# Six second-layer weight chunks split early, and the late low parts moved to VectorE

## What was changed

- Slots: chunk 10 of the first layer goes to a spare slot, which shares its memory with the attention's key, value and transposed-probability tiles. The slots of chunks 2 to 7 then come free for chunks 11 to 16.
- Splits: a table says which chunks are split behind each unit. Units 7, 8 and 9 (long) split two chunks each, units 10, 11 and 12 one, units 13 and 14 none. Six chunks of the second layer (11 to 16) are split by then, where it was four.
- Low parts: chunk 17's up low goes to GpSimd, in the attention. From chunk 19 on, gate low and all down lows from chunk 17 on are made by VectorE, where it was GpSimd. VectorE makes them ahead of the first group (down of 17 to 20) and behind each group's truncation (gate and up of 19, 20, 21, then down of 21); before, its up low came between product and truncation.

```diff
+SPLITS_AT = {3: (4,), 4: (5,), 5: (6,), 6: (7,), 7: (8, 9), 8: (10, 11), 9: (12, 13), 10: (14,), 11: (15,), 12: (16,)}
+SPARE = NS
+SLOTS = [*range(NS), 0, 1, SPARE, *range(2, NS), 0, 1, 2, 3, 4]
 def slot_of(g):
-    return g % NS if g < NI else (g - NI + NS // 2) % NS
+    return SLOTS[g]
...
+        spare_gu = sb("spare_gu", [P, 4 * SEQ], F32R)
+        kT_hi, kT_lo, v_hi, v_lo = (spare_gu[:, q * SEQ:(q + 1) * SEQ] for q in range(4))
...
+        spare_d = sb("spare_d", [P, 2 * D], F32R)
+        pT_hi, pT_lo = (spare_d[:, q * D:(q + 1) * D].rearrange("p (t m) -> p t m", t=TT) for q in range(2))
...
 # GpSimd
-            gate_low(NI + 4)
-            gate_low(NI + 5)
+            gate_low(NI + 6)
+            up_low(NI + 6)
+            gate_low(NI + 7)
             root("att", 0)
-            gate_low(NI + 6)
             root("in3", 0)
-            gate_low(NI + 7)
-            late_down_low(NI + 4)
-            gate_low(NI + 8)
-            late_down_low(NI + 5)
-            gate_low(NI + 9)
-            gate_low(NI + 10)
-            for g in range(NI + 6, NG):
-                late_down_low(g)
             root("ffn1", 0)
...
 # ScalarE (likewise VectorE with up_down_low)
-                if u + 1 < NI + NS // 2:
-                    split_high(u + 1)
+                for g in SPLITS_AT.get(u, ()):
+                    split_high(g)
...
 # ScalarE, behind the attention
-            d_high(NI + 4)
-            gu_high(NI + 6)
+            d_high(NI + 6)
+            d_high(NI + 7)
...
-            gu_high(NI + 7)
-            d_high(NI + 5)
+            d_high(NI + 8)
+            d_high(NI + 9)
...
 # ScalarE, in group j
                 if j < len(LATE):
                     gu_high(LATE[j])
-                else:
-                    d_high(DOWN_BESIDE[j - len(LATE)][0])
+                elif j == len(LATE):
+                    d_high(NG - 1)
...
 # VectorE, in the attention
-            up_low(NI + 4)
             dve.wait_ge(oT_hi_ready, 1)
...
-            up_low(NI + 5)
+            up_low(NI + 7)
...
 # VectorE, ahead of the groups
-            up_low(NI + 6)
+            for g in range(EARLY, NG - 1):      # EARLY = NI + 6
+                down_low(g)
...
 # VectorE, in group j
-                if NI + 7 + j < NG:
-                    up_low(NI + 7 + j)
                 if j >= 2:
                     dve.wait_ge(quant_transposed, j - 1)
                 truncate(n * P, quant[:, j % 2], quant_ready, 1, j)
+                if j < len(LATE):
+                    gate_low(LATE[j])
+                    up_low(LATE[j])
+                elif j == len(LATE):
+                    down_low(NG - 1)
```

More of the change, by code:

```diff
@@ L60 @@
 NGRP = len(GROUPS)
+EARLY = NI + 6
+SPLITS_AT = {3: (4,), 4: (5,), 5: (6,), 6: (7,), 7: (8, 9), 8: (10, 11), 9: (12, 13), 10: (14,), 11: (15,), 12: (16,)}
 LATE = list(range(NI + NS, NG))
-LATE_D = NI + NS // 2
-DOWN_BESIDE = [[NI + 6, NI + 7], [NI + 8, NI + 9], [NI + 10]]
 GRP_OF = {i: j for j, group in enumerate(GROUPS) for i in group}
@@ L153, in build_two_layers @@
         wide_lo = sb("wide_lo", [P, KC * D], F32R)
-        kT_hi = sb("kT_hi", [P, SEQ], F32R)
-        kT_lo = sb("kT_lo", [P, SEQ], F32R)
+        spare_gu = sb("spare_gu", [P, 4 * SEQ], F32R)
+        kT_hi, kT_lo, v_hi, v_lo = (spare_gu[:, q * SEQ:(q + 1) * SEQ] for q in range(4))
         qT_hi = sb("qT_hi", [P, P], F32R)
         qT_lo = sb("qT_lo", [P, P], F32R)
-        v_hi = sb("v_hi", [P, TT * P], F32R)
-        v_lo = sb("v_lo", [P, TT * P], F32R)
         prob = sb("prob", [P, SEQ])
-        pT_hi = sb("pT_hi", [P, TT, P], F32R)
-        pT_lo = sb("pT_lo", [P, TT, P], F32R)
+        spare_d = sb("spare_d", [P, 2 * D], F32R)
+        pT_hi, pT_lo = (spare_d[:, q * D:(q + 1) * D].rearrange("p (t m) -> p t m", t=TT) for q in range(2))
         oT_hi = sb("oT_hi", [P, P], F32R)
@@ L219, in build_two_layers @@
             "in_shift_ready neg_mean_ready mean_own_ready att_centred silu1_scale_ready")
-        late_d_lo_ready, eps_mix_ready = sems("late_d_lo_ready eps_mix_ready")
+        eps_mix_ready = sem("eps_mix_ready")
         y_ready, transposed, xT_hi_ready, xT_lo_ready = sems("y_ready transposed xT_hi_ready xT_lo_ready")
@@ L255, in wqkv, with gu_parts @@
             return w[:, (3 * k + a) * P:3 * (k + 1) * P]
+        def gu_parts(g):
+            s = slot_of(g)
+            if s == SPARE:
+                return (spare_gu[:, 0:2 * SEQ].rearrange("p (a k m) -> p a k m", a=2, k=KC),
+                        spare_gu[:, 2 * SEQ:].rearrange("p (a k m) -> p a k m", a=2, k=KC))
+            return wgu_hi[:, s], wgu_lo[:, s]
         def down_parts(g):
+            if slot_of(g) == SPARE:
+                return spare_d[:, 0:D], spare_d[:, D:]
             if g < NI + NS:
@@ L311, in wait_d_split @@
         def wait_d_split(eng, g):
-            if g < LATE_D:
-                eng.wait_ge(d_lo_ready, g + 1)
-            else:
-                eng.wait_ge(late_d_lo_ready, g - LATE_D + 1)
+            eng.wait_ge(d_lo_ready, g + 1)
         def before_in_slot(g):
@@ L410, in gate_low @@
             def gate_low(g):
-                r, s = raw_place(g)[0], slot_of(g)
+                r, (hi, lo) = raw_place(g)[0], gu_parts(g)
                 pool.wait_ge(gu_hi_ready, g + 1)
-                G.tensor_tensor(wgu_lo[:, s, 0].rearrange("p k m -> p (k m)"), raw_gu[:, r, 0:KC * P],
-                                f32(wgu_hi[:, s, 0].rearrange("p k m -> p (k m)")),
+                G.tensor_tensor(lo[:, 0].rearrange("p k m -> p (k m)"), raw_gu[:, r, 0:KC * P],
+                                f32(hi[:, 0].rearrange("p k m -> p (k m)")),
                                 ALU.subtract).then_inc(gate_lo_ready, 1)
             def up_low(g):
-                r, s = raw_place(g)[0], slot_of(g)
+                r, (hi, lo) = raw_place(g)[0], gu_parts(g)
                 pool.wait_ge(gu_hi_ready, g + 1)
-                G.tensor_tensor(wgu_lo[:, s, 1].rearrange("p k m -> p (k m)"), raw_gu[:, r, KC * P:],
-                                f32(wgu_hi[:, s, 1].rearrange("p k m -> p (k m)")),
+                if g == NI + 6:
+                    pool.wait_ge(up_lo_ready, g)
+                G.tensor_tensor(lo[:, 1].rearrange("p k m -> p (k m)"), raw_gu[:, r, KC * P:],
+                                f32(hi[:, 1].rearrange("p k m -> p (k m)")),
                                 ALU.subtract).then_inc(up_lo_ready, 1)
@@ L444, in _ @@
             set_bias_row.calls = 0
[L446 to L450, removed]
             def mask_chunk(k):
@@ L485, in _ @@
             root("in1", 3)
-            for g in range(3, NI + NS // 2 - 1):
+            for g in range(3, EARLY):
                 gate_low(g)
@@ L490, in _ @@
                         attw_low(k)
-            pool.wait_ge(gate_lo_ready, NI + NS // 2 - 1)
+            pool.wait_ge(gate_lo_ready, EARLY)
             set_bias_row(LAST_A)
-            gate_low(NI + NS // 2 - 1)
-            pool.wait_ge(gate_lo_ready, NI + NS // 2)
             set_bias_row(NU - 1)
@@ L524, in gu_high @@
             def gu_high(g):
-                (r, used), s = raw_place(g), slot_of(g)
+                r, used = raw_place(g)
                 act.wait_ge(gu_loaded[r], 16 * used)
                 wait_gu_slot(act, g)
-                S.copy(wgu_hi[:, s].rearrange("p a k m -> p (a k m)"), raw_gu[:, r]).then_inc(gu_hi_ready, 1)
+                S.copy(gu_parts(g)[0].rearrange("p a k m -> p (a k m)"), raw_gu[:, r]).then_inc(gu_hi_ready, 1)
             def d_high(g):
@@ L662, in _ @@
             k_high(1)
-            gu_high(NI + 4)
+            gu_high(NI + 6)
             act.wait_ge(max_scaled, 1)
@@ L675, in _ @@
             S.activation(diag_hi[:], ident[:], ACT.Identity, scale=row_total[:]).then_inc(diag_hi_ready, 1)
-            gu_high(NI + 5)
+            gu_high(NI + 7)
             act.wait_ge(mixed, 1)
@@ L724, in _ @@
                     transposed_group(j - 2)
-                if j >= len(LATE):
-                    for g in DOWN_BESIDE[j - len(LATE)][1:]:
-                        d_high(g)
             act.wait_ge(mean_own_ready, 1)
@@ L822, in up_low, with gate_low @@
             def up_low(g):
-                r, s = raw_place(g)[0], slot_of(g)
+                r, (hi, lo) = raw_place(g)[0], gu_parts(g)
                 dve.wait_ge(gu_hi_ready, g + 1)
[L826 to L829, removed]
+                if g in (2, NI + 7):
+                    dve.wait_ge(up_lo_ready, g)
+                V.tensor_tensor(lo[:, 1].rearrange("p k m -> p (k m)"), raw_gu[:, r, KC * P:],
+                                f32(hi[:, 1].rearrange("p k m -> p (k m)")),
                                 ALU.subtract).then_inc(up_lo_ready, 1)
+            def gate_low(g):
+                r, (hi, lo) = raw_place(g)[0], gu_parts(g)
+                dve.wait_ge(gu_hi_ready, g + 1)
+                if g == NI + 8:
+                    dve.wait_ge(gate_lo_ready, g)
```

(15 more changed lines are left out.)

## What the kernel has to compute

```python
def layer0(x):                                          # x: (2, 512, 512), float32
    x = x + norm(norm(x) @ (weight * block_mask).T)
    h = norm(x)
    return x + norm((silu(h @ Wg0.T + bg) * (h @ Wu0.T + bu)) @ Wd0.T + bd)   # 1376 wide

def layer1(x):
    x = x + norm(attention(norm(x), Wqkv, bqkv) @ Wo + bo)
    h = norm(x) / 128
    inter = silu(h @ Wg1.T) * (h @ Wu1.T)               # 1376 wide
    q = trunc(clip(inter * 128, -128, 127))
    return x + norm(trunc(clip((q @ Wd1.T) * 128, -128, 127)))
```

## Where the time went without the edit

| | |
|---|---|
| median of 3 runs | 190.38 us (188.91 to 190.47) |
| the profiled execution's own time, and its span | 189.23 us, 187.0 us |
| spans of the 8 cores | 182.3 to 187.0 us |
| TensorE busy, 73.1 to 99.0 us (long units) | 25.90 of 25.90 us |
| VectorE, ScalarE, GpSimd busy in the same stretch | 12.54, 10.02, 5.98 us |
| TensorE, VectorE, GpSimd busy, 158 to 171 us (second feed-forward) | 9.87, 12.00, 5.13 of 13.00 us |
| attention's closing additions (VectorE line 1052, two of 128x256, from 145.41 us) | 1.89 us |

### Its profile

How to read it: one execution, slowest core, us unless ns; L and a number is a source line. 1 busy time by engine, 2 the same in 40 slices (tenths; PEclk the granted TensorE clock), 3 DMA queues, 4 the chain that set the end, 5 groups by cost and what they waited for, 6 DMA issues and landing times.

```text
span 187.0 us, 2768 instructions; the slowest of 8 cores (182.3 to 187.0 us)
## 1 busy us (share of the span) xinstructions
PE 163.3 (87%) x957; PEld 139.1 (74%) x957; DVE 132.9 (71%) x254; ACT 87.3 (47%) x160; POOL 71.8 (38%) x70
## 2 busy tenths in 40 slices
PE   7289997999999999999999999999999796785620
PEld 7177774999998888888889999988989584563410
DVE  1267789985876754472636677979989899998564
ACT  3122274547655371441434355237779663655320
POOL 0024149761334863330303355223123495445101
PEclk9955599999999999999999999999999999999885
DMA  5999894422276205995043436300003333010001
GB/s 136 134 313 281 198 338 148 80 96 56 35 277 195 59 0 177 319 344 172 19 149 106 134 114 187 139 5 0 0 0 128 102 112 112 0 56 4 0 0 56
DMA packets 9662, 22.35 MB, mean 120 GB/s; under 512 B 1584, under 2 KB 2096, under 8 KB 9648
## 3 DMA queue, kind: packets, MB, share of 16 engines
q1 hardware_dynamic: 9648, 22.17, 39.1%
HBM read 21.90 MB, written 0.26 MB: 119 GB/s over the span
## 4 chain that ended last, share of the span: by engine, by line
PE 63%; DVE 18%; issue 7%; DMA 5%; POOL 2%; ACT 2%; SPq 1%; POOLq 0%; DVEq 0%; ACTq 0%
PE ring L1152 12%; PE ring L1149 12%; PE ring L1148 12%; PE acc L1140 5%; PE acc L1141 5%; PE acc L1142 5%; DMA raw_gu<-mask_dram 5%; PE acc L1186 3%; DVE wgu_lo L828 3%; DVE stats L750 3%; PE acc L1159 2%; DVE prob L1089 2%; PE acc L1193 1%; DVE prob L1086 1%; POOL wide_lo L450 1%
## 5 line engine op out<-in xcount | busy, mean ns | idle before, releaser
L414 POOL TENSOR_TENSOR wgu_lo<-raw_gu,wgu_hi 128x512 fp32r<-128x512 f32 x22 | 34.7, 1575 | 51.4 <-ACT wgu_hi L528 51.3
L1149 PE MATMUL ring<-xT_hi,wgu_lo 128*128 128x256 f32 (+1 forms) x136 | 39.6, 314 | 0.0
L1148 PE MATMUL ring<-xT_hi,wgu_hi 128*128 128x256 f32 (+1 forms) x136 | 39.6, 314 | 0.0
L1148 PEld LDWEIGHTS ring<-xT_hi,wgu_hi 128*128 128x128 f32 x136 | 25.8, 190 | 2.1
L1149 PEld LDWEIGHTS ring<-xT_hi,wgu_lo 128*128 128x128 f32 x136 | 25.9, 190 | 1.9
L1152 PE MATMUL ring<-xT_lo,wgu_hi 128*128 128x256 f32 (+1 forms) x136 | 26.1, 314 | 0.0
L408 POOL TENSOR_TENSOR rstd<-var_eps,minus_half 128x1 f32<-128x1 f32 x19 | 11.0, 579 | 35.0 <-DVE var_eps L757 25.7
L828 DVE TENSOR_TENSOR wgu_lo<-raw_gu,wgu_hi 128x512 fp32r<-128x512 f32 x20 | 18.3, 916 | 8.3 <-ACT wgu_hi L528 8.3
L528 ACT CAST wgu_hi<-raw_gu 128x1024 fp32r<-128x1024 f32 x22 | 23.0, 1047 | 1.9 <-DMA raw_gu<-ffn_gu_dram 1.9
L556 ACT CAST g_hi<-prod 128x256 fp32r<-128x256 f32 (+2 forms) x17 | 8.0, 470 | 31.4 <-DVE prod L901 31.4
L1152 PEld LDWEIGHTS ring<-xT_lo,wgu_hi 128*128 128x128 f32 x136 | 20.8, 191 | 1.5
(11 more groups left out here) (194 smaller groups left out, 325.4 us busy)
## 6 DMA issues: line engine op xcount, KB each, us to landing
raw_gu<-ffn_gu_dram SPq DMA_DIRECT2D x22, 512.0 KB, 4.3
raw_d<-ffn_d_dram SPq DMA_DIRECT2D x22, 256.0 KB, 4.6
x<-x_in_dram SPq DMA_DIRECT2D x4, 256.0 KB, 5.7
raw_gu<-mask_dram SPq DMA_DIRECT2D x4, 256.0 KB, 8.0
raw_gu<-w_mix_dram SPq DMA_DIRECT2D x4, 256.0 KB, 7.7
raw_gu<-w_qkv_dram SPq DMA_DIRECT2D x1, 768.0 KB, 4.6
bo<-b_o_dram SPq DMA_DIRECT2D x1, 256.0 KB, 4.5
raw_gu<-w_o_dram SPq DMA_DIRECT2D x1, 256.0 KB, 5.7
```

The source lines that it names most:

```text
L414: G.tensor_tensor(wgu_lo[:, s, 0].rearrange("p k m -> p (k m)"), raw_gu[:, r, 0:KC * P], f32(wgu_hi[:, s, 0].rearrange("p k m -> p (k m)") ...
L1148: nc.tensor.matmul(dst, w[0], m[0], start=start and q == 0, stop=False)
L1149: nc.tensor.matmul(dst, w[late], m[1 - late], start=False, stop=False)
```

## Forecast, written ahead of the run

VectorE's truncation chain in the second feed-forward was taken to set the end. 22.45 - 17.5 - 1.0 gave 3.9 us; closing additions (0.9, less 0.5) made about 4.3 us: 186.0 us predicted, between 183.8 and 188.6.

## Measured

Faster: a run takes 4.6% less time than it did.

The changed kernel takes 181.1 us (median of 4 runs, 180.5 to 181.68) against 189.93 us beside it. The ratio is 0.954, with a 95% interval from 0.948 to 0.960.

The account below looks back on a forecast made before the run.

Parts of the forecast that it names:

- the additional splits hide in the first feed-forward: First feed-forward: a second chunk in a long unit adds about 2.5 us VectorE and 1.7 us ScalarE, hidden behind busy TensorE.
- The 13.6 us set beside a long unit's additional work: First feed-forward: roughly 13.6 us, to which a second chunk in a long unit adds its VectorE and ScalarE work.
- VectorE's chain ends last in the second feed-forward: Second feed-forward: VectorE's truncation chain, almost without a gap, sets the end, and TensorE waits for its quantized tiles.
- its long steps are GpSimd's doing: Second feed-forward: a VectorE step of 0.43 us alone takes 1.40 us while GpSimd makes a low part in 1.33 us.
- The forecast of the periods: Second feed-forward, first to last product: three periods of 3.9 us, one 3.2, one 2.6; 17.5 us against 22.45.
- A low part was counted at its duration of 0.68 us: Second feed-forward: two low parts behind the truncation add 1.36 us to a 2.56 us period.
- what lies ahead of the first product: Before the second feed-forward's first product: down parts delay 1.0 us, closing additions return 0.9, a new low part may take 0.5.
- The four down parts: VectorE, ahead of the second feed-forward's first product: four down parts, 2.7 us, delay it by about 1.0 us.
- the closing additions: End of the attention: additions taking 1.89 us beside GpSimd should give back some 0.9 us.
- a new low part of GpSimd in the attention: Attention: GpSimd's new low part may take 0.5 us of what the closing additions give back.
- TensorE's clock at the end: Last products of the second feed-forward: the prediction has no term for the clock.
- The strongest way to a slower kernel: Second feed-forward: VectorE's long steps are not GpSimd's doing; six added 0.68 us parts lengthen its chain, about 194 us.

## Looking back

### Why the forecast was too small

The main cause of the gain, 6.9 us in the traces of which 5.3 lie between the first and the last product of the second feed-forward, is that nothing of GpSimd's runs beside VectorE's chain there any more, at a load that VectorE can carry because two more chunks are split in the first. In the kernel before, 128x512 subtractions on GpSimd held VectorE's steps between tiles in SBUF for as long as they lasted (1.40 us instead of 0.42 for one of 128x256). Giving GpSimd 11 unrelated subtractions in the changed kernel, whose results nothing uses, took it from 181.1 to 190.06 us, as slow as the kernel before (ratio 1.001, 0.996 to 1.007).

Point by point:

- That the additional splits hide in the first feed-forward was right. TensorE stayed busy 25.90 of 25.90 us from 73.1 to 99.0 us, while VectorE's work there rose from 12.54 to 19.53 us and ScalarE's from 10.02 to 14.44 for three chunks more. From the first layer norm to VectorE's two additions that close the attention it takes 121.31 to 121.36 us on every core, against 121.30 to 121.37. The 13.6 us set beside a long unit's additional work is in no row: the products of the long units start 8.16 us apart (79.64, 87.80, 95.96), and the work hid in that.
- That VectorE's chain ends last in the second feed-forward, and that its long steps are GpSimd's doing, was right. The forecast of the periods, from one group's product to the next, had three of 3.9 us, then 3.2 and 2.6, 17.5 in all; the trace has 3.75, 3.75, 3.82, 3.22 and 2.61, 17.15 against 22.45 before. This term gave 5.30 us where 4.95 stood in the sum. A low part was counted at its duration of 0.68 us, but back to back they start 0.60 to 0.61 us apart.
- Wrong in size: what lies ahead of the first product. The four down parts there were to delay it by 1.0 us, the closing additions to give back 0.9, and a new low part of GpSimd in the attention was to take 0.5. The new low part cost nothing, as the times from the first layer norm show. The down parts took 2.41 us (148.39 to 150.80) where one up low part had taken 1.70 us beside GpSimd, so they cost 0.7 us. They began 1.0 us sooner behind the start of the closing additions (3.27 us against 4.28), which no longer waited for GpSimd. Set against that start, the first product came 0.32 us sooner where it was forecast 0.1 later. With the 0.5 us of the new low part that is 0.9 us. The rows, before:

```profile
145.41 1.89 DVE L1052 SCALAR_TENSOR_TENSOR y<-y,rstd,x 128x256 f32<-128x256 f32 x2
149.69 1.70 DVE L828 TENSOR_TENSOR wgu_lo<-raw_gu,wgu_hi 128x512 fp32r<-128x512 f32 x1
```

and after:

```profile
145.12 0.88 DVE L1053 SCALAR_TENSOR_TENSOR y<-y,rstd,x 128x256 f32<-128x256 f32 x2
```

- Missing from the sum, which put it at nothing: TensorE's clock at the end. This is the largest step that failed. Before, the granted clock fell to 0.51 of full speed from 176 to 179 us, behind stretches in which TensorE was busy 1.03 of 3.00 and 1.26 of 2.00 us, and the last products of 512 columns took 0.63 us each. After, on the slowest core, it was 1.00, behind 2.16 of 3.00 and 1.36 of 2.00 us, and they took 0.39. 0.51 is close to the lower of its two levels, 1.2 GHz. The Trainium skill (TensorE: Matmul & The Clock Gate, What's actually happening) says that the gate goes by how busy TensorE has been recently; the traces agree. Filling TensorE's waits with idle matmuls in the kernel before, nothing else changed, brought the last stretch from 3.51 to 2.2 us and the kernel from 189.4 to 187.77 us. This is 1.3 us of the change's gain on six of its eight cores, the slowest among them, and 0.8 on the other two. The rows of the clock (stretch, length, busy us of TensorE, its weight loads, VectorE, ScalarE and GpSimd, then granted clock, DMA share and GB/s), before:

```profile
171.00:174.00 3.00, 1.03 (x5) 0.51 (x5) 2.90 (x5) 1.28 (x4) 2.54 (x2) 1.00 0.02 5
174.00:176.00 2.00, 1.26 (x6) 0.74 (x7) 1.36 (x6) 1.38 (x4) 0.00 (x0) 1.00 0.00 0
176.00:179.00 3.00, 3.00 (x7) 1.90 (x7) 0.00 (x0) 0.27 (x1) 0.00 (x0) 0.51 0.00 0
```

and after:

```profile
165.00:168.00 3.00, 2.16 (x10) 1.29 (x8) 2.31 (x8) 1.51 (x5) 0.00 (x0) 1.00 0.00 0
168.00:170.00 2.00, 1.36 (x7) 0.75 (x6) 1.41 (x7) 1.38 (x4) 0.00 (x0) 1.00 0.03 8
170.00:172.30 2.30, 1.70 (x7) 1.12 (x7) 0.09 (x2) 0.72 (x3) 0.00 (x0) 1.00 0.00 0
```

- Together: 4.3 forecast, plus 0.35, 0.9 and 1.3, is 6.9 us, what the two traces show from the closing additions to the end (39.30 and 32.42 us). Two more parts stand in the executions on record, 19 of the kernel before and 4 of the changed one. The device time is longer than the slowest core's span by 2.1 to 2.3 us before and by 1.9 after, which makes 0.3 us; why is open. And the slowest core lies 2.4 us above the mean of the eight before and 1.4 after, while the mean itself fell from 184.9 to 177.8, by 7.1 us. The traces have this spread of the cores already at the first layer norm, and to the same extent in both kernels, so that the 1.0 us is likely chance in four executions and not the change's; this is argued, not shown. These three, 7.1, 0.3 and 1.0, make up 8.4 us. That is close to 8.3 us, the gain against the median of the 19 executions (189.4 us); the 8.8 us are against a median of four.

The strongest way to a slower kernel, that VectorE's long steps are its own and its additional subtractions only lengthen the chain, fell: with the late gate and down lows given back to GpSimd, eight fewer on VectorE, the kernel took 185.31 us instead of 181.1, 2.2 us more from the closing additions to the end.

The two halves need each other. With only the move from GpSimd to VectorE and four early chunks, the kernel took 187.97 us (ratio 0.987): 17 subtractions on VectorE, 14 of them within the five periods, kept these at 22.6 to 23.2 us. Part of that is the clock: TensorE waited 5.1 us for a low part, and behind the wait its products ran at the lower level on all eight cores (0.63 us instead of 0.39). VectorE in turn waited 0.78 us for them on the slowest core. With the two chunks more split early and the late gate and down low parts on GpSimd, it took 185.31 us (0.973): 19.9 us, with eight of GpSimd's twelve subtractions left in the stage. With both, 17.15. From the closing additions to the end the halves give 1.4 to 2.1 and 4.7 us, and both of them hold the 1.3 us of the clock and about 0.9 us ahead of the first product.

The Trainium skill (SBUF — State Buffer, Who interferes with whom) has VectorE and GpSimd take one pair of SBUF ports as an exclusive lock, held for a whole instruction, when a VectorE instruction has two SBUF inputs and GpSimd reads SBUF, or when it runs in a 2-port mode. The traces agree: beside GpSimd's subtractions of 1.2 to 1.4 us, a comparison of two SBUF tiles took 1.40 us instead of 0.42 and a subtraction 1.25 instead of 0.29. The minimum with one SBUF input took 1.17 us instead of 0.29; in which mode it ran, no row shows. The product with one input in PSUM kept its 0.47 us.

### What to carry to other kernels

When the last stage is a chain of short VectorE steps, GpSimd is not a free helper there: compare the duration of one step with and without a GpSimd instruction beside it, and count a subtraction moved to VectorE at its own 0.6 us, against the 0.7 to 1.1 us by which a GpSimd subtraction beside it held a VectorE step here. Make room first, by moving work to a stage that TensorE bounds; moving alone gave 1.3% here, both gave 4.6%. When waits in front of TensorE shrink, look for rows at the lower clock behind them, and put their difference into the sum. Look at what the moved work covered, too: the low part between product and truncation stood in a wait for ScalarE, and with it moved behind the truncation VectorE waits 0.48 to 0.56 us there in each of the five periods. One low part put back in that place in four of them should give up to 2 us more, an estimate from these waits that no run tests; TensorE, busy 15.09 of 17.15 us, leaves about as much.

### What the runs showed of the hardware

- VectorE and GpSimd alternate instruction by instruction. With five GpSimd subtractions in a row, VectorE's truncation steps started 1.20 and 1.18 us apart, and each GpSimd instruction took 1.23 us. A VectorE step lost 0.72 to 0.88 us (1.17, 1.15 and 1.01 us instead of 0.29, 0.42 and 0.29), and in the kernel before up to 1.1 us (1.38 instead of 0.28).
- TensorE's clock at the end hung on short waits. In the kernel before, three waits of 1.70, 1.97 and 0.74 us for quantized tiles ahead of the last products went with the lower level on seven of eight cores (3.51 us from the last quantized tile to the final truncation); on the eighth it began before these products and ended among them (2.86 us). Cut to 0.35, 0.41 and 0.28 us by idle matmuls, they left all eight cores at full speed (2.21 to 2.24 us). In the changed kernel six cores had full speed there and two did not throughout (2.75 us), and with the unrelated work on GpSimd five of eight took 2.89 to 3.10 us.
- A single long wait had the same effect in the middle of the stage. With all low parts on VectorE, TensorE waited 5.11 us and then ran twelve products of 512 columns at a granted clock of 0.50, in 4.98 us (164.56 to 169.54), on one core; the lower level stood behind that wait on all eight.
